# A third GpSimd negation in even rounds, and a GpSimd copy in odd rounds, in the mode mixing of a spectral convolution

**Trace summary.** One profiled execution on the slowest core, in us unless ns is written; L12 is line 12 of the kernel. 1 busy time (PEld: TensorE's weight loads), 2 busy tenths in 40 slices (PEclk: granted clock), 3 DMA queues, 4 the chain that ended last, 5 costly groups with the idle time before them and its releaser, 6 DMA issues. The chain is left out here.

```text
span 703.3 us, 21438 instructions
## 1 busy us (share of the span) xinstructions
PE 627.9 (89%) x7539; PEld 562.3 (80%) x7539; DVE 526.0 (75%) x1322; ACT 446.2 (63%) x1030; POOL 244.3 (35%) x440
## 2 busy tenths in 40 slices
PE   6998999999999999999999998379989999888850
PEld 3697988989999999999899997268878888777740
DVE  5577999997998998998998754688855665555540
ACT  4864765755877787787797564269995664444430
POOL 0000412421431540451352144455534555444440
PEclk9998999999999999999999999579999999999985
DMA  9397999855655656655655332000005999999999
GB/s 252 97 291 207 241 249 245 226 150 165 180 166 152 180 162 169 174 155 158 176 167 147 111 102 62 4 4 4 4 4 92 206 206 206 206 206 206 206 207 170
DMA packets 161094, 111.08 MB, mean 158 GB/s; under 512 B 5001, under 2 KB 144393, under 8 KB 161033
## 3 DMA queue, kind: packets, MB, share of 16 engines
q1 hardware_dynamic: 143625, 76.70, 39.6%
q0 software_dynamic: 17408, 33.56, 26.3%
HBM read 43.13 MB, written 67.11 MB: 157 GB/s over the span
## 5 line engine op out<-in xcount | busy, mean ns | idle before, releaser
L735 ACT ACTIVATE arena<-bank,bias_x,rstd_x 128x128 f32<-128x128 f32 x512 | 193.4, 463 | 86.9 <-PE bank L547 84.4
L547 PE MATMUL bank<-arena 128*128 128x128 f32 x1024 | 141.9, 282 | 0.9 <-ACT arena L712 0.9
L565 PE MATMUL bank<-arena 128*128 128x128 f32 x1024 | 136.1, 276 | 0.8 <-ACT arena L735 0.8
L586 PE MATMUL bank<-t,arena 128*128 128x64 f32 x1024 | 130.5, 271 | 1.3 <-ACT arena L727 1.1
L586 PEld LDWEIGHTS bank<-t,arena 128*128 128x128 f32 x1024 | 125.4, 193 | 2.9 <-issue 2.0
L565 PEld LDWEIGHTS bank<-arena 128*128 128x128 f32 x1024 | 125.1, 193 | 1.1 <-ACT arena L735 1.0
L547 PEld LDWEIGHTS bank<-arena 128*128 128x128 f32 x1024 | 124.5, 192 | 1.8 <-ACT arena L712 1.0
L959 DVE TENSOR_TENSOR arena<-arena,bank 128x512 f32<-128x512 f32 x128 | 87.4, 683 | 36.1 <-PE bank L565 34.7
L680 PE MATMUL bank<-wall,t 128*64 128x256 f16 x1536 | 97.0, 276 | 15.2 <-DVE wall L1054 15.2
L361 POOL TENSOR_TENSOR mstage<-mstage,dc 32x1 f32<-32x1 f32 x15 | 2.7, 180 | 304.7 <-ACT mstage L768 304.7
L472 POOL DMA_DIRECT2D out_dram<-wall x64 | 77.1, 1205 | 87.0 <-DVE wall L1060 81.1
(11 more groups left out here) (105 smaller groups left out, 711.5 us busy)
## 6 DMA issues: line engine op xcount, KB each, us to landing
arena<-in_x_dram SPq DMA_DIRECT2D x64, 512.0 KB, 4.2
out_dram<-arena SPq DMA_DIRECT2D x128, 256.0 KB, 2.5
out_dram<-wall POOLq DMA_DIRECT2D x64, 512.0 KB, 18.8
wall<-in_w_real_dram SPq DMA_DIRECT2D x16, 256.0 KB, 3.7
wall<-in_w_imag_dram SPq DMA_DIRECT2D x16, 256.0 KB, 4.2
arena<-in_tables_band_dram SPq DMA_DIRECT2D x1, 711.0 KB, 4.2
t<-in_tables_dram SPq DMA_DIRECT2D x1, 256.0 KB, 6.0
t<-in_tables_dram SPq DMA_DIRECT2D x1, 176.0 KB, 2.3
```

Of the source, the lines that this page charges most:

```text
L547: mm = pe.matmul(ps_1[j % 2][:, q * P:(q + 1) * P], xs[:, e, c, :], tband[:, 0, c, :], start=True, stop=True)
L565: mm = pe.matmul(ps_2[k][:, q * W:(q + 1) * W], v[:, k, q, :], tband[:, 1, Q * jk + q, :], start=True, stop=True)
L586: mm = pe.matmul(ps_f1[:, q * 2 * MODES:(q + 1) * 2 * MODES], x1[:, (j - FL) % 4, q, :], fh, start=True, stop=True)
L735: ac = act.activation(v[:, j % 2, q, :], ps_1[j % 2][:, q * P:(q + 1) * P], ACT.Identity, bias=bias_x[:, e, c:c + 1], scale=rstd_x[:, e, c ...
```

**Starting point.**

- time, median of 3 runs: 707.68 us (703.24 to 707.95)
- profiled execution: time / span: 704.98 us / 703.3 us
- mean granted TensorE clock: 0.956
- busy over the span: PE 627.9, PEld 562.3, DVE 526.0, ACT 446.2, POOL 244.3 us
- in the mixing, line 456 (GpSimd's negations): 64 operations, 40.1 us
- in the mixing, line 1024 / 1026 (VectorE's copies / negations): 96 operations, 35.3 us / 64 operations, 20.4 us
- in the mixing, line 795 (ScalarE's copies): 32 operations, 19.6 us

**Task.**

```python
x = x + _L0_conv_ref(_gn(x), L0_conv_weight)          # 9x9 depthwise Gaussian, edge padding
x = x + _L1_conv_ref(_gn(x), L1_conv_weight_real, L1_conv_weight_imag)

# _L1_conv_ref
x_ft = jnp.fft.rfft2(x, norm='ortho')
x_crop = x_ft[:, :, :32, :32]
w = (weight_real + 1j * weight_imag).astype(jnp.complex64)
out_modes = jnp.einsum('bixy,ioxy->boxy', x_crop, w)  # the mixing
out_ft = zeros; out_ft[:, :, :32, :32] = out_modes
return jnp.fft.irfft2(out_ft, s=(128, 128), norm='ortho')
```

**Change tried.** Even rounds: GpSimd negates block 1 as well, which VectorE did. Odd rounds: GpSimd copies the low term of block 3 (a subtraction of zero), which ScalarE did together with the high term, and then negates blocks 2 and 3 as before. The semaphore counts follow.

```diff
@@ GpSimd
             def fill(g, k):
                 m = NK * g + k
                 wait(pool, s_mx, m - 1)
-                for q in (2, 3):
+                if k % 2:
+                    pool.tensor_tensor(xdiag[3 * C:4 * C, k % 2, 1, :, 1:3, 3, :], modes[3 * C:4 * C, g, k, 1, :, :, :],
+                                       zeros[3 * C:4 * C, 0:1].unsqueeze(2).unsqueeze(3).broadcast_to([C, KYC, 2, B]),
+                                       ALU.subtract).then_inc(s_xp, 1)
+                for q in (2, 3) if k % 2 else (1, 2, 3):
                     mine = slice(q * C, (q + 1) * C)
@@ TensorE
-                pe.wait_ge(s_xv, 5 * m + 5)
-                pe.wait_ge(s_xp, 2 * m + 2)
+                pe.wait_ge(s_xv, 9 * (m // 2) + (9 if m % 2 else 4))
+                pe.wait_ge(s_xp, 3 * m + 3)
                 pe.wait_ge(s_xa, m + 1)
@@ ScalarE
                 q = KQ - 1
-                src = modes[q * C:(q + 1) * C, g, k, :, :, :, :].rearrange("p t y r b -> p (t y) r b")
-                dst = xdiag[q * C:(q + 1) * C, k % 2, :, :, 1:3, q, :].rearrange("p t y r b -> p (t y) r b")
+                terms = 2 - k % 2
+                src = modes[q * C:(q + 1) * C, g, k, 0:terms, :, :, :].rearrange("p t y r b -> p (t y) r b")
+                dst = xdiag[q * C:(q + 1) * C, k % 2, 0:terms, :, 1:3, q, :].rearrange("p t y r b -> p (t y) r b")
                 act.copy(dst, src).then_inc(s_xa, 1)
@@ VectorE
-                    if q < 2:
+                    if q < 1 + k % 2:
                         dve.tensor_scalar(dst[:, :, 0, :], src[:, :, 1, :], -1.0, None, ALU.mult).then_inc(s_xv, 1)
```

**Outcome.** Change in run time: +0.46%.

The changed kernel takes 706.62 us in the median of 20 runs (703.26 to 712.27); the kernel before, over 20 runs, takes 703.12 us (700.20 to 708.86). The ratio is 1.0046, with a 95% interval of 1.0024 to 1.0068: slower by 0.46%, or 3.2 us. The forecast was 8 us slower. (The 715.5 us of the forecast stood on the first three runs of before, whose median of 707.68 us is 4.6 us above that of the 20 runs; the ratio is free of that.)

A forecast was written before the change was run, and what follows sets the result against it. VectorE's fill, held up by GpSimd, was taken to bound each pair: 6 x 0.65 plus 3 x 0.22 is 4.6, up to 4.9 us with waiting, against 4.25. Over 16 pairs, 8 us more: 715.5 us, range 706 to 722.

The forecast's parts named there:

- One VectorE operation for each GpSimd operation: Mixing: one VectorE SBUF operation passes per GpSimd operation, holding up four of ten before (4.2 us), six of nine after.
- the growth of a pair: Mixing, an even and an odd round: 0.35 to 0.65 us more, from 4.25 us to 4.6 to 4.9.
- the waiting that was added on top of it: Up to 0.3 us of VectorE waiting for ScalarE, added to the new pair's 4.6 us.
- the number of pairs: The growth was taken for each of the mixing's 16 pairs, giving 5.6 to 10.4 us, 8 taken.
- VectorE's fill sets the end of a pair: Steady mixing: PE waits once in each pair, 0.42 us, for VectorE's last copy of a fill.
- the negation taken from VectorE: The change takes one negation of about 0.21 us from VectorE in each pair, leaving it nine operations.
- ScalarE's shorter copy: The change takes about 0.3 us from ScalarE in each pair, estimated as half of its 0.61 us copy.
- The strongest way to the other side: VectorE slips between GpSimd's operations; relieved VectorE and ScalarE shorten each pair by 0.2 to 0.3 us: 703.5 us; no separate chance.

**Why the prediction was right in its direction and too large in its size.**

**The main cause** of the longer time is that a GpSimd operation holds up VectorE's copies and negations that read and write SBUF, and the added GpSimd operations held up one more of them in the fill that TensorE waits for. In the chain of waits the second copy of VectorE's odd fill went from 0.28 to 0.72 us and the last one from 0.73 to 0.60 us, so that a pair of rounds went from 4.23 to 4.54 us, at a granted TensorE clock of 1.00 in both. Two more GpSimd operations for each pair that nobody waits for, in the kernel before, made it slower by 1.36% (1.0084 to 1.0188), 712.24 against 703.23 us, with TensorE waiting for VectorE and never for GpSimd. That rules out that GpSimd's own results came too late; in the changed kernel they are there 0.6 to 1.0 us before the matmuls that need them.

**"One VectorE operation for each GpSimd operation" had the mechanism right and the count wrong, and its sum came out near by luck.** The prediction read from a negation of 0.63 us instead of 0.21 and a copy of 0.71 instead of 0.28 that VectorE is held up behind GpSimd. That held: the median copy takes 0.586 us in the changed kernel. It then let every GpSimd operation hold up one, four of ten VectorE operations in the old pair and six of nine in the new one, and got 3.9 and 4.6 us. In the 11 steady pairs 22 of 110 take over 0.4 us before and 44 of 99 after: two of ten, then four of nine. The other two GpSimd operations of each pair run mostly beside VectorE's low part, which is not held up. And the sum left out this low part, which VectorE works on twice in each pair:

```profile
L1031 DVE TENSOR_TENSOR arena<-bank,arena x32: 424/425/426, 456.3 to 522.6; 128x256 f16<-128x256 f32 x32
```

Two operations too many taken as held up, and 0.85 us of work left out, nearly cancel, so that 4.6 us stands beside a measured 4.54. Counted by the single operations of one pair in each trace, the held ones take 1.47 us more than free ones in the changed kernel and 0.84 before, 0.62 us more; the freed negation gives back 0.13 and a shorter wait 0.17. That is an estimate of 0.32 us, near the measured 0.305.

The Trainium skill, page "SBUF — State Buffer", section "SBUF: two separate sides", states that VectorE and GpSimd share one pair of ports, which the one that starts first holds for its whole instruction, against VectorE operations in a 2-port mode or with two SBUF inputs. The traces agree: VectorE's low part, which reads one input from PSUM, took 424 to 427 ns in all of its 32 executions in the changed kernel, beside a GpSimd that is busy nearly all the time, while the copies spread from 270 to 725 ns.

**The first mis-sized term is the growth of a pair, with the waiting that was added on top of it.** The prediction took 0.5 us, from a bracket of 0.35 to 0.65 whose upper end holds 0.3 us of waiting for ScalarE; 0.305 was measured. VectorE's wait for ScalarE's cast ahead of the odd fill, 0.29 us before, is down to 0.11 in the changed kernel (474.56 to 474.67 us). It was room on the even side, which is filled before a pair gets longer. The freed negation of 0.21 us gives 0.13 us of such room: with GpSimd as before and the moved pieces of work simply left out, this wait grew from 0.29 to 0.42 us. Blocked time and waiting do not add where the one fills the other.

**The second is the number of pairs.** The prediction multiplied by 16. Up to the matmuls of round 7 the mixing took 18.53 us before and 18.49 us after. Two things differ in this first stretch, and no run separates them. VectorE was already held up more often in the kernel before (13 of 40 operations, against two of ten later). And TensorE's granted clock was at its lower level (1.2 GHz) up to 467.0 us before, but only up to 463.0 us after: from round 4 to round 5 the kernel before took 2.39 us without a wait of TensorE, and 1.87 us for the same work at the higher level. Eleven pairs at 0.305 us and 0.4 us in the last two rounds make 3.75 us in the two traces, and 3.2 us by the ratio of times. Both errors together turned these into 8.

**The time itself came near for another reason.** 706.62 us lies just inside the forecast's 706 to 722 only because the forecast stood on three runs of before with a median of 707.68 us, where 20 runs give 703.12. Added to that, even the smallest growth of the forecast, 5.6 us, would be 708.7 us.

**"VectorE's fill sets the end of a pair" was only half of it.** The prediction deducted the negation taken from VectorE. It was worth nothing in the steady pair, and so was ScalarE's shorter copy: with GpSimd as before and the two pieces of work simply left out, the pair stayed at 4.23 us and the time at 0.998 of before (0.995 to 1.001). Both pieces were off the loop that sets the pair, which goes from the matmuls of an odd round over the cast and VectorE's low part to the fill of the next odd round. Leaving out one negation of VectorE in the odd rounds as well brought the pair to 3.98 us in the mean and the time to 0.994 (0.991 to 0.997).

**Which half of the change costs.** The odd rounds' copy, which GpSimd takes from ScalarE, gave alone a pair of 4.54 us and 1.0049 (1.0022 to 1.0076), all of the loss. It fills the gap between GpSimd's groups of operations in which VectorE's second copy used to pass. The even rounds' negation alone, which GpSimd takes from VectorE, gave 1.0021 (0.9996 to 1.0046), a loss in the trace (4.47 us for a pair) that the times do not separate from none.

**The strongest way to the other side** was that VectorE slips most of its operations in between GpSimd's and gains from the relief. Five of nine did slip in, and still nothing was gained: with GpSimd's work unchanged the relief did not shorten the pair, and with the work moved VectorE was held up more.

**What to carry to other kernels.**

Work given to GpSimd, from whichever engine, is also paid for by VectorE when VectorE has SBUF copies to do at the same time; here the part that cost came from ScalarE. Read the minimum beside the median and the maximum of such a copy, and ask what lies in GpSimd's gaps before filling them. Follow one turn of the chain of waits before counting an engine's work as saved; an engine with a share of 0.87 can have a whole fill off the loop, and a wait of it there takes in what is added. The Trainium skill states in "Perfetto Trace Analysis", section "Optimizing Scalar/DVE Operations", that moving operations between VectorE and GpSimd might not help. The traces agree: VectorE's negation moved alone gave a time of 1.0021 of before (0.9996 to 1.0046), no gain.

**What was not expected of the hardware.**

A blocked VectorE operation ends 0.08 us (a negation) to 0.15 us (a copy) after GpSimd's operation, so a start only 0.05 us behind GpSimd's costs a whole one: in the kernel before, the last copy of a fill starts at 473.94 us, GpSimd at 473.89, and the copy takes 0.71 us instead of 0.28. With one more negation of VectorE left out in the odd rounds, this copy starts ahead of GpSimd's in every second odd round, and the pairs take 3.74 and 4.23 us in turn, where the same negation left out in the even rounds alone had left them all at 4.23.

GpSimd gives way as well, but less: its negations take 605 ns undisturbed, and the five in a row in the changed kernel take 605 to 683 ns, 645 in the mean, with 75 ns from the end of one to the start of the next.
